# Embedding, attention and routing on one core: the routing tail dealt out among the score pairs of the first pass, four embedding slots inside the second

## The chip, the cores and the metric

The kernel runs on one core of one Trainium2 chip. The metric is the device time of one execution in microseconds. Three executions of the kernel before took 1571.16, 1573.96 and 1579.8 us, median 1573.96 us. A further execution was profiled.

## What is computed

Eight batches of 512 tokens pass through one transformer layer, in fp32. Cut to what matters:

```
xb   = 2*pi * x[..., None] * freq_bands                 # 576 values x 6 bands per token
h    = einsum(concat(sin(xb), cos(xb)), W)              # embedding, 6912 features to 192
q, k, v = split(h @ w_qkv.T + b_qkv)                    # 12 heads of 16
a    = softmax(q k^T / 4) v                             # 512 x 512 scores per head
h1   = layernorm(h + a @ w_proj.T + b_proj)
probs = softmax(h1 @ gate_w.T); top 2 of 8 experts, places by a running count, at most 1280 each
y    = experts (RMS norm, silu(g)*u, w2) on the rows so placed
out  = layernorm(h1 + weighted sum of each token's two rows)
```

## The kernel before

Three parts follow one another: `tok_attention` (embedding, attention, and the tail: projection, layer norm, routing and the scatter of the rows), `experts`, and `combine`. The change lies in `tok_attention` alone.

The order on each engine is written out by hand, and semaphores join the engines. Each engine runs `attention(i, ...)` once per batch i; batches in the middle are one loop body. While batch i is in attention, batch i+1 (`bt`) is embedded and the tail of batch i-1 is done.

**Embedding.** A batch has 14 steps (`STEPS`) of two slots each, a sine slot and a cosine slot; the last step is half as long, so that 28 slots hold 27 slots' worth. Per step ScalarE rounds x times frequency to whole turns (`turns`, L645, L649), VectorE subtracts (`angle`, L409, L415) and takes the absolute value (L421), ScalarE takes two sines (`features`, L657, L661), and TensorE multiplies each slot by 8 weight tiles (`embed`, L797; the trace shows each product as two, so 16 a slot) into `tokacc` in PSUM.

**One call of attention on TensorE.** Values of batch i (L877, into `tokacc`); tail of batch i-1 in four pieces (projection L819, transposes L810, logits L832, places L839 and L841) with five embedding steps between them (`T_STEPS`); then the first pass, 24 units of scores (L899), whose row maxima VectorE takes (L570), with the other 18 slots between them, one after a unit (`a_slots`); then the second pass, 12 groups of two score units (L927), for which ScalarE takes the exponential (L737), and `weigh` (L914) multiplies by the values. The transposes of the next batch's h and its three query and key products (L810, L856) stand in groups 0, 2, 3 and 6, and the maxima's rows are turned by L863. All units go in turn through two PSUM pairs, `pair0` and `pair1`: a unit waits until what was in its pair has been read.

**Other queues.** h of the next batch leaves `tokacc` by one ScalarE copy (`embedding_leaves`, L674) after the last slot. `normalise` (L444 to L448, VectorE) divides a third of the attention's output by its sums; the last third is done ahead of the tail. SyncE loads x (L338), saves h1 (L342), spreads the maxima (L363) and, after the last score unit of the second pass, issues 24 DMAs (L355) that lay the next batch's q and k parts out in `qx` and `kx`. The last batch has nothing to embed, and its tail of batch i-1 stands in the second pass.

## Time and profile before

| | |
|---|---|
| three runs, median (lowest to highest) | 1573.96 us (1571.16 to 1579.8) |
| the profiled execution, its own time | 1584.42 us |
| its span, first to last instruction | 1582.6 us |
| granted TensorE clock, mean over the span | 0.915 |
| busy: TensorE, weight load, VectorE, ScalarE, GpSimd | 87%, 71%, 59%, 52%, 15% |
| embedding products (L797) | 608.1 us busy |
| all score maxima (L570) | 229.3 us busy, 192 of 1222 ns |

The share of an engine is an average over stages with different limits. `tok_attention` takes the span up to about 1189 us; batches 1 to 6 take about 140 us each, and a batch's time is the distance between two starts of its values (L877): 228.50, 367.87, 507.96, 651.98, 791.35, 935.34, 1072.89 us. Within a batch the first pass is taken here from the values to the first unit of the second pass, the second pass from there to the next values.

### The profile page before, as it was taken

What the parts mean: (1) busy time and instruction counts of PE and PEld (TensorE: products, weight loads), DVE (VectorE), ACT (ScalarE), POOL (GpSimd) and SP (SyncE); (2) the same over time, 40 slices, a digit from 0 to 9 for tenths busy, and PEclk for the clock granted to TensorE, in tenths of its full rate; (3) what the DMA queues carried; (4) which work ended last, traced back from release to release, by engine and by line L of the source; (5) the groups of instructions that cost most, each with busy time, mean ns of one, the idle gap of its engine ahead of it and who ended that gap; (6) DMA issues with size and microseconds to landing.
All of it is one profiled execution on the core that took longest, in us unless ns stands there. A gap on an engine that the chain in (4) does not pass through costs nothing. (4 is left out here: it accounts for less than half of the span.)

```text
span 1582.6 us, 23586 instructions
## 1 busy us (share of the span) xinstructions
PE 1371.4 (87%) x8416; PEld 1117.5 (71%) x8416; DVE 929.4 (59%) x1606; ACT 826.2 (52%) x1270; POOL 232.7 (15%) x244
## 2 busy tenths in 40 slices
PE   7989989988998999899889989985853998999960
PEld 7978739856873985598388649842433998999960
DVE  7335646755764574567467547746563675666645
ACT  6634554565456445544744455461423665666637
POOL 0000002101200120030012003000021235232223
PEclk9979999999999997999999889996776999999985
DMA  8640022004101200410030030004104432332116
GB/s 345 240 60 14 21 38 49 19 21 70 33 20 28 56 20 21 61 42 9 17 66 32 21 57 28 5 1 60 61 31 171 157 103 61 118 117 74 49 32 239
DMA packets 55276, 105.41 MB, mean 67 GB/s; under 512 B 19314, under 2 KB 39904, under 8 KB 53683
## 3 DMA queue, kind: packets, MB, share of 16 engines
q1 hardware_dynamic: 48018, 91.83, 21.5%
q0 software_dynamic: 6912, 12.63, 2.4%
q8 instruction: 33, 0.54, 0.1%
q10 hardware_dynamic: 288, 0.21, 0.0%
q14 instruction: 25, 0.20, 0.0%
HBM read 52.46 MB, written 34.68 MB: 55 GB/s over the span
## 5 line engine op out<-in xcount | busy, mean ns | idle before, releaser
L797 PE MATMUL tokacc<-wk,feat 128*128 128x192 f32 x3456 | 608.1, 332 | 22.1 <-ACT feat L657 21.0
L797 PEld LDWEIGHTS tokacc<-wk,feat 128*128 128x128 f32 x3456 | 563.3, 191 | 59.3 <-issue 34.2
L570 DVE TENSOR_REDUCE mx<-pair 128x2 f32<-128x1024 f32 x192 | 229.3, 1222 | 125.3 <-PE pair L899 120.9
L657 ACT ACTIVATE feat<-early 128x1024 f32<-128x1024 f32 x112 | 114.9, 1026 | 293.9 <-DVE early L409 231.7
L737 ACT ACTIVATE pr<-pair 128x1024 f32<-128x1024 f32 x192 | 185.6, 1043 | 85.3 <-PE pair L927 85.0
L1143 PE MATMUL psG<-zz,w13h 128*128 128x256 f32 x960 | 170.9, 286 | 0.0
L409 DVE SCALAR_TENSOR_TENSOR early<-early,fb,turn 128x1024 f32<-128x1024 f32 x96 | 122.7, 1278 | 38.8 <-ACT turn L645 34.0
L1143 PEld LDWEIGHTS psG<-zz,w13h 128*128 128x128 f32 x960 | 138.4, 192 | 0.0
L927 PEld LDWEIGHTS pair<-qx,kx 49*128 49x128 f32 x384 | 37.4, 206 | 133.2 <-ACT pr L737 77.9
L1143 PE MATMUL psG<-zz,w13l 128*128 128x256 f32 x640 | 129.1, 284 | 0.0
L661 ACT ACTIVATE feat<-turn 128x1024 f32<-128x1024 f32 x112 | 113.4, 1013 | 24.9 <-PE tokacc L797 24.9
L991 POOL TENSOR_SCALAR rstd<-mv 128x4 f32<-128x4 f32 x8 | 6.6, 827 | 811.0 <-DVE mv L473 811.0
L927 PE MATMUL pair<-qx,kx 49*128 49x512 f32 x384 | 96.2, 532 | 33.2 <-ACT pr L737 20.8
L914 PE MATMUL side<-pr,v 128*32 128x512 f32 x768 | 116.3, 665 | 6.3 <-ACT pr L737 5.9
L1353 POOL DMA_INDIRECT pick_out<-ysb,zin x80 | 87.3, 1091 | 229.1 <-DVE ysb L1289 215.9
L899 PE MATMUL pair<-kx,qx 48*128 48x512 f32 x384 | 95.5, 520 | 24.4 <-DMA kx<-low 13.3
L645 ACT ACTIVATE turn<-early,fb 128x1024 int32<-128x1024 f32 x96 | 110.2, 1148 | 3.7
L1143 PEld LDWEIGHTS psG<-zz,w13l 128*128 128x128 f32 x640 | 98.6, 190 | 0.0
L1227 ACT ACTIVATE sg<-psG 128x256 f32<-128x256 f32 x160 | 60.1, 381 | 54.6 <-PE psG L1143 54.0
L1007 POOL DMA_INDIRECT slot_rows<-z,sidx x64 | 68.2, 1066 | 137.4 <-DVEq L545 103.8
L1301 DVE TENSOR_TENSOR av<-sg,psG 128x256 f32<-128x256 f32 x160 | 66.8, 418 | 30.5 <-ACT sg L1227 26.1
L899 PEld LDWEIGHTS pair<-kx,qx 48*128 48x128 f32 x384 | 36.3, 196 | 67.0 <-issue 28.8
(138 smaller groups left out, 1574.7 us busy)
## 6 DMA issues: line engine op xcount, KB each, us to landing
early<-in_x SPq DMA_DIRECT2D x16, 512.0 KB, 3.7
slot_rows<-pr SPq DMA_DIRECT2D x4, 1930.0 KB, 16.4
zin<-slot_rows SPq DMA_DIRECT2D x40, 193.0 KB, 2.4
pick_out<-osb SPq DMA_DIRECT2D x8, 768.0 KB, 19.1
qx<-high SPq DMA_DIRECT2D x64, 96.0 KB, 3.7
kx<-high SPq DMA_DIRECT2D x64, 96.0 KB, 3.4
early<-in_w SPq DMA_DIRECT2D x4, 1536.0 KB, 6.6
w13r<-in_w SPq DMA_DIRECT2D x4, 1536.0 KB, 6.7
```

Of the source, the lines that this page charges most:

```text
L409: nc.vector.scalar_tensor_tensor(out=frac[:, s, :], in0=xt[:, c:c + 2, :].rearrange("p c n -> p (c n)"), scalar=fb[:, f:f + 1], in1=turn[: ...
L570: nc.vector.tensor_reduce(mx[x][:, t, k:k + n + 1:n], p[:, :, :], AX.X, ALU.max, negate=True).then_inc(left[place(i, first_a(i) + u)[0]], 1)
L645: nc.scalar.activation(turn[:, s, :], xt[:, c:c + 2, :].rearrange("p c n -> p (c n)"), ACT.Copy, scale=fb[:, f:f + 1]).then_inc(turn_in, 1)
L657: nc.scalar.activation(feat[:, 2 * e % RING_F, 0:n], frac[:, s, 0:n], ACT.Sin, scale=TWO_PI).then_inc(feat_in, 1)
L661: nc.scalar.activation(feat[:, (2 * e + 1) % RING_F, 0:n], turn[:, s, 0:n].bitcast(F32), ACT.Sin, bias=HALF_PI, scale=-TWO_PI).then_inc(fe ...
L737: nc.scalar.activation(pr[:, n % 2, 2 * j:2 * j + 2, :], p[:, :, :], ACT.Exp, scale=HD ** -0.5).then_inc(left[place(i, u)[0]], 1)
L797: last = nc.tensor.matmul(tokacc[:, t, 0:D], feat[:, slot % RING_F, m * SEQ + t * P:m * SEQ + (t + 1) * P], wk[:, kt, :], start=(slot == 0 ...
L899: last = nc.tensor.matmul(p[:, s, :], qx[rows, j, t * P:(t + 1) * P], kx[rows, j, :], start=True, stop=True)
L914: last = nc.tensor.matmul(side[32 * j:32 * j + 32, 0, :], v[:, t, 4 * q + j, :], pr[:, n % 2, j, :], start=(t == 0), stop=(t == TILES - 1))
L927: last = nc.tensor.matmul(p[:, m, :], kx[rows, j, t * P:(t + 1) * P], qx[rows, j, :], start=True, stop=True)
L1143: last = nc.tensor.matmul(psG[c][:, j, :], w[p][:, k, cols], zz[m % 2][:, k, :], start=(x == 0), stop=(x == 4))
L1353: nc.gpsimd.indirect_dma_start(out=ybuf, out_offset=bass.IndirectOffsetOnAxis(ap=zin[m % NG][:, s, 0:1].bitcast(U32), axis=0), in_=ysb[m % ...
```

## The change

- The values go through the PSUM pairs, not `tokacc`, so that `tokacc` is free for the next embedding as soon as the three products have been read.
- The four tail pieces become units of the first pass, each among the score units (`MID_UNITS`). The first pass goes by twos of units; after each two come one or two embedding slots (`MID_SLOTS`), 24 in all.
- The first four slots of the batch after next stand in groups 8 to 11 of the second pass (`EMBED_AT`). The third product moves from group 6 to group 5.
- `feat` becomes a ring of 7 buffers, in which turns, fractions and features are written in place; `turn` and `frac` go. ScalarE's `make(e)` does the turns of step e+1 and then the features of step e; one step's turns (`turns(nxt, 3)`) stand after group 4 of the second pass, one step's features (`features(nxt, 2)`) at its end, ahead of the last `leave`.
- VectorE takes a two's maxima first, then what was put off (`normed`, `scaled`, the last `normalise`), then the angles of the two before. In the second pass the transposes' copies come ahead of the late maxima.
- q and k parts are spread in three lots of 24 DMAs, each a third as large (32 KB instead of 96), after groups 3, 7 and 11 (`spread_group`). For the last batch ScalarE issues 24 of the 72 itself, ahead of its copy of the values.

The diff, cut:

```diff
+MID_UNITS = (V2 + A24[0:6] + [("t", 0)] + A24[6:11] + [("t", 1)] + A24[11:14] + [("t", 2)] + A24[14:17]
+             + [("t", 3)] + A24[17:])
+FIRST_UNITS = V2 + A24
+MID_SLOTS = [2, 2, 2, 1, 1, 1, 2, 1, 2, 1, 2, 1, 2, 2, 2]
+FIRST_SLOTS = [2, 2, 2, 1, 2, 2, 1, 2, 2, 2, 2, 2, 2]
...
+def steps_made(g, some):
+
+    if not some:
         return []
+    return ([3] if g == 0 else []) + [s // 2 + 2 for s in some if s % 2 == 0]
...
-            def attention(i, bt, nxt, has_tail=True):
+            def attention(i, bt, nxt):
...
                 if bt is not None:
-                    filled_up(sp, i, first_a(i) + A_UNITS + B_UNITS - 1)
-                    spread_parts(bt)
+                    for g in range(QUADS):
+                        filled_up(sp, i, b_unit(i, TILES * g + TILES - 1, 1))
+                        sp.sem_inc(alone, 1)
+                        spread_group(bt, g)
...
+                for g, two, some in twos(i):
+                    coming, later = later, []
+                    for kind, u in two:
+                        if kind == "a":
...
+                            nc.vector.tensor_reduce(mx[x][:, t, k:k + n + 1:n], p[:, :, :], AX.X, ALU.max, negate=True
+                                                    ).then_inc(left[place(i, unit(i, ("a", u)))[0]], 1)
+                        elif kind == "t":
+                            (residual, turned, picked, placed)[u]()
+                            if u < 2:
+                                later.append((normed, scaled)[u])
+                    if g == 1 and not is_first(i):
+                        normalise(i - 1, QUADS - 1)
+                    for part in coming:
+                        part()
+                    made = steps_made(g, some)
+                    for e in coming_steps + (made[0:1] if g == 0 else []):
+                        which, step = step_of(bt, nxt, e + 1)
+                        if which is not None:
+                            angle(which, step)
+                    coming_steps = made[1:] if g == 0 else made
...
+            def make(bt, nxt, e):
+
+                made, ahead = step_of(bt, nxt, e), step_of(bt, nxt, e + 1)
+                if ahead[0] is not None:
+                    turns(*ahead)
+                if made[0] is not None:
+                    features(*made)
...
+            def attention(i, bt, nxt):
+                if is_last(i):
+                    act.wait_ge(low_in, 3 * i + 3)
+                    for g in range(1, QUADS):
+                        for to, w, s, jh, n, src in pieces:
+                            if jh:
+                                first, at = w * 64 + jh * 32 + s * HD, 64 * s + HD * n
+                                act.dma_start(to[at:at + HD, 2 * g + jh, :].bitcast(F32),
+                                              src[first:first + HD, g, :].bitcast(F32)).then_inc(qk_spread[g], 16)
...
+                for g, two, some in twos(i):
+                    for kind, x in two:
+                        if kind == "v":
+                            values(i, x)
+                        elif kind == "a":
+                            first_pass(i, x)
+                        else:
+                            tail[x](i - 1, i)
...
+                    for slot in some:
+                        embed(bt, slot)
...
+                    if n >= EMBED_AT and nxt is not None:
+                        embed(nxt, n - EMBED_AT)
```

How it moves the instructions, at three places. On TensorE, in the loop body, after the values of a middle batch; `wp`, `osb` are the projection's operands, `kx`, `qx` a score unit's. Before:

```order
L819 MATMUL pair<-wp,osb 128x192 x12
L797 MATMUL tokacc<-wk,feat 128x192 x8
L797 MATMUL tokacc<-wk,feat 128x192 x8
L797 MATMUL tokacc<-wk,feat 128x192 x8
L797 MATMUL tokacc<-wk,feat 128x192 x8
L810 MATMUL pair<-cst,h 96x128 x8
```

And now:

```order
L954 MATMUL pair<-kx,qx 128x512 x4
L866 MATMUL tokacc<-wk,early 128x192 x8
L888 MATMUL pair<-wp,osb 128x192 x12
L954 MATMUL pair<-kx,qx 128x512 x2
L866 MATMUL tokacc<-wk,early 128x192 x8
L954 MATMUL pair<-kx,qx 128x512 x4
```

The projection stood first, ahead of two embedding steps; now eight slots and six score units come ahead of it, and one slot follows.

On VectorE, at the end of the loop body's first pass (`mx` the maxima, the pairs of rows after them one step's angle, `hTh` the copy that waits for the transposes of h). Before:

```order
L409 SCALAR_TENSOR_TENSOR early<-early,fb,turn 128x1024
L421 TENSOR_SCALAR turn<-early 128x1024
L570 TENSOR_REDUCE mx<-pair 128x2
L570 TENSOR_REDUCE mx<-pair 128x2
L570 TENSOR_REDUCE mx<-pair 128x2
L576 CAST mrow<-side 4x512
L427 CAST hTh<-tokacc 96x1024
```

And now:

```order
L619 TENSOR_REDUCE mx<-pair 128x2
L619 TENSOR_REDUCE mx<-pair 128x2
L440 SCALAR_TENSOR_TENSOR early<-early,fb 128x1024
L457 TENSOR_SCALAR early<-early 128x1024
L440 SCALAR_TENSOR_TENSOR early<-early,fb 128x1024
L457 TENSOR_SCALAR early<-early 128x1024
L468 CAST hTh<-tokacc 96x1024
```

The last angle stood ahead of the last three maxima; two angles now stand behind the last two.

On ScalarE, at the same place (`early<-early,fb` are turns, the pairs after them sines, `h` the copy that TensorE's transposes wait for, `pr` the exponentials). Now:

```order
L717 ACTIVATE early<-early,fb 128x1024
L728 ACTIVATE early<-early 128x1024
L729 ACTIVATE early<-early 128x1024
L746 ACTIVATE h<-tokacc 128x768
L801 ACT_TABLE_LOAD
L801 ACTIVATE pr<-pair 128x1024
```

Before, the two sines came first and the turns after them, ahead of the same copy; the sines now wait for the angle that stands behind the last maxima.

## Rows read from the trace of the kernel before

**Rows 1.** Windows: first to last us, length, busy of PE, PEld, DVE, ACT, POOL, PEclk.
```profile
97.68:191.96 94.28, 91.91 (x512) 81.71 (x513) 53.50 (x53) 44.65 (x47) 0.00 (x0) 0.95 0.22 40
651.98:754.84 102.86, 96.83 (x568) 86.17 (x564) 69.08 (x107) 47.20 (x56) 15.38 (x13) 0.98 0.21 45
754.84:780.79 25.95, 23.01 (x123) 9.64 (x124) 10.20 (x10) 18.16 (x22) 0.00 (x0) 0.87 0.00 0
780.79:791.35 10.56, 8.73 (x60) 2.30 (x56) 5.50 (x5) 9.24 (x11) 0.00 (x0) 1.00 0.16 19
935.34:1036.30 100.96, 96.45 (x568) 86.10 (x565) 67.22 (x105) 42.80 (x52) 15.38 (x13) 0.98 0.17 33
1072.89:1117.61 44.72, 23.04 (x86) 10.79 (x82) 31.16 (x28) 2.06 (x4) 0.00 (x0) 0.56 0.32 49
```

**Rows 2.** Timeline, PE, batch 3: projection, embedding runs, logits; start, us, idle before.
```profile
513.85 5.84 PE L819 MATMUL pair<-wp,osb 128*128 128x192 f32 x24 [2.96 <-DVE osb L448]
...
526.12 5.47 PE L797 MATMUL tokacc<-wk,feat 128*128 128x192 f32 x32 [1.23 <-ACT feat L657]
...
532.30 5.37 PE L797 MATMUL tokacc<-wk,feat 128*128 128x192 f32 x32
537.50 1.85 PE L832 MATMUL pair<-gw,h1T 96*128 96x8 f32 x16
```

**Rows 3.** Timeline, PE, first pass of batch 3: slots among score units.
```profile
558.34 2.87 PE L797 MATMUL tokacc<-wk,feat 128*128 128x192 f32 x16
...
561.57 2.87 PE L797 MATMUL tokacc<-wk,feat 128*128 128x192 f32 x16
...
565.03 2.87 PE L797 MATMUL tokacc<-wk,feat 128*128 128x192 f32 x16
```

**Rows 4.** Timeline, PE, second pass of batch 2: one group without a wait.
```profile
487.34 0.73 PE L927 MATMUL pair<-qx,kx 49*128 49x512 f32 x4
...
489.00 0.50 PE L927 MATMUL pair<-qx,kx 49*128 49x512 f32 x2
```

**Rows 5.** Windows: the same stretch of batch 3, with its low clock.
```profile
610.81:641.40 30.59, 27.71 (x122) 11.47 (x122) 10.19 (x10) 18.14 (x22) 0.00 (x0) 0.72 0.00 0
```

**Rows 6.** Timeline, all engines, batch 3: from the first pass to the second.
```profile
609.68 0.50 PE L899 MATMUL pair<-kx,qx 48*128 48x512 f32 x2 [0.52 <-DVE mx L570]
...
610.81 0.49 PE L927 MATMUL pair<-qx,kx 49*128 49x512 f32 x2 [0.63 <-DVE mx L570]
610.97 0.79 ACT L674 ACTIVATE h<-tokacc 128x768 f32<-128x768 f32 x1
...
612.37 1.08 PE L810 MATMUL tokacc<-cst,h 128*96 128x128 f32 x8
```

**Rows 7.** Groups of instructions, DVE: busy, mean ns of one, idle before.
```profile
L570 DVE TENSOR_REDUCE mx<-pair 128x2 f32<-128x1024 f32 x192 | 229.3, 1222 | 125.3 <-PE pair L899 120.9 <-DVE sidx L543 1.2
L409 DVE SCALAR_TENSOR_TENSOR early<-early,fb,turn 128x1024 f32<-128x1024 f32 x96 | 122.7, 1278 | 38.8 <-ACT turn L645 34.0 <-issue 3.0 <-DVE run L520 1.8
L446 DVE RECIPROCAL den<-den 128x512 f32<-128x512 f32 x24 | 80.5, 3353 | 0.8
L421 DVE TENSOR_SCALAR turn<-early 128x1024 int32<-128x1024 int32 x112 | 75.6, 675 | 3.9
```

**Rows 8.** Window: the tail's picks on DVE, batch 2's.
```profile
539.39:542.53 3.14, 3.14 (x20) 3.14 (x20) 2.59 (x21) 0.00 (x0) 0.00 (x0) 1.00 0.00 0
```

**Rows 9.** Groups of instructions, ACT: sines, turns.
```profile
L657 ACT ACTIVATE feat<-early 128x1024 f32<-128x1024 f32 x112 | 114.9, 1026 | 293.9 <-DVE early L409 231.7 <-DVE early L415 55.5 <-PE tokacc L797 6.5
L645 ACT ACTIVATE turn<-early,fb 128x1024 int32<-128x1024 f32 x96 | 110.2, 1148 | 3.7
```

**Rows 10.** Timeline, SP: first and last rows of 24 DMA issues of batch 3.
```profile
505.43 0.56 SPq L355 DMA_DIRECT2D qx<-high  x1
...
520.67 0.59 SPq L355 DMA_DIRECT2D kx<-low  x1
```

**Rows 11.** Timeline, PE: the first score unit of the last batch.
```profile
1089.14 1.22 PE L899 MATMUL pair<-kx,qx 48*128 48x512 f32 x4 [13.31 <-DMA kx<-low]
```

More of the change, by code:

```diff
@@ new lines, with is_first, is_last, units_of @@
+MID_SLOTS = [2, 2, 2, 1, 1, 1, 2, 1, 2, 1, 2, 1, 2, 2, 2]
+FIRST_SLOTS = [2, 2, 2, 1, 2, 2, 1, 2, 2, 2, 2, 2, 2]
+LATE_TAIL = [2, 4, 6, 8]
+H_AT = 0
+QK_STEPS = {2: 0, 3: 1, 5: 2}
+LATE_ROWS_AT = 1
+EMBED_AT = NPV - B_SLOTS
+def is_first(i):
+    return isinstance(i, int) and i == 0
+def is_last(i):
+    return isinstance(i, int) and i == BATCHES - 1
+def units_of(i):
+    return FIRST_UNITS if is_first(i) or is_last(i) else MID_UNITS
+def twos(i):
+    units, slots = units_of(i), FIRST_SLOTS if is_first(i) else MID_SLOTS
+    at = B_SLOTS
+    for g in range(len(units) // 2):
+        some = [] if is_last(i) else list(range(at, at + slots[g]))
+        at += len(some)
+        yield g, units[2 * g:2 * g + 2], some
@@ L120, in first_a @@
[L120 to L135 removed]
+    before = 0 if is_first(i) else (len(FIRST_UNITS) + B_UNITS) // 2 + (len(MID_UNITS) + B_UNITS) // 2 * (i - 1)
@@ L138, with tail_unit @@
+    return u % 2, before + u // 2
+def b_unit(i, n, s=0):
+    tails = sum(n >= at for at in LATE_TAIL) if is_last(i) else 0
+    return len(units_of(i)) + 2 * n + s + tails
+def tail_unit(j, i, x):
+    if isinstance(j, int) and j == BATCHES - 1:
+        return len(MID_UNITS) + B_UNITS + x
+    if is_last(i):
+        return b_unit(i, LATE_TAIL[x]) - 1
+    return unit(i, ("t", x))
 C_ID, C_UP, C_ONE, C_IOTA, C_MASK, C_HPI, C_NHALF, C_DST = 0, 128, 256, 384, 392, 394, 395, 399
@@ L449, in normalise, with tail @@
                 dve.wait_ge(onorm_in, i * QUADS + q + 1)
-            def tail(j, i, units, between):
+            def tail(j, i):
                 steps = [0]
@@ L620, in _ @@
             dve.wait_ge(preset, PRESETS)
-            angle(1, 0)
+            for e in range(3):
+                angle(1, e)
             transposed(0)
-            for g in range(3):
+            for g in range(QUADS):
                 rest(0, g)
-            attention(0, 1, 2, has_tail=False)
+            fraction(1, 3)
+            size(1, 3)
+            attention(0, 1, 2)
             with dve.Fori(1, BATCHES - 2) as i:
@@ L630, in _ @@
             normalise(BATCHES - 1, QUADS - 1)
-            tail(BATCHES - 1, BATCHES - 1, range(UNITS, UNITS + TAIL_UNITS), lambda x: None)
+            for part in tail(BATCHES - 1, BATCHES - 1):
+                part()
         @block.scalar
@@ L753, in attention @@
                     groups(0, NPV)
+                if nxt is not None:
+                    features(nxt, 2)
                 leave(QUADS - 1)
@@ L758, in _ @@
             act.wait_ge(fband_in, 16)
-            for e in range(RING_T):
-                turns(0, e)
+            turns(0, 0)
             act.wait_ge(const_in, 16)
             for e in range(STEPS):
-                features(0, e)
+                make(0, 1, e)
                 if e == 6:
@@ L864, in maxima_rows, with values @@
                 last.then_inc(done, 1)
-            def attention(i, bt, has_tail=True):
-                last_one = isinstance(i, int) and i == BATCHES - 1
-                def gap(x):
-                    for e in T_STEPS[x]:
-                        if bt is not None:
-                            embed(bt, 2 * e)
-                            embed(bt, 2 * e + 1)
-                pe.wait_ge(low_in, 3 * i + 3)
-                for t in range(TILES):
+            def values(i, x):
+                p = pair_free(i, unit(i, ("v", x)))
+                for t in range(2 * x, 2 * x + 2):
@@ new lines, in first_pass @@
+            def first_pass(i, u):
+                j, t = u // TILES, u % TILES
+                if u % (2 * TILES) == 0:
+                    pe.wait_ge(qk_spread[j // 2], 16 * 24 * (i + 1))
+                p = pair_free(i, unit(i, ("a", u)))
+                for s in range(2):
+                    rows = slice(64 * s, 64 * s + 3 * HD)
+                    last = nc.tensor.matmul(p[:, s, :], qx[rows, j, t * P:(t + 1) * P], kx[rows, j, :],
+                                            start=True, stop=True)
+                last.then_inc(full, 1)
@@ new lines, in attention @@
+            def attention(i, bt, nxt):
+                for g, two, some in twos(i):
+                    for kind, x in two:
+                        if kind == "v":
[4 more added lines that the diff above has]
+                            tail[x](i - 1, i)
+                    if ("a", 19) in two:
+                        has_left(pe, i, unit(i, ("a", TILES * EARLY - 2)))
+                        has_left(pe, i, unit(i, ("a", TILES * EARLY - 1)))
+                        maxima_rows(0, mrow_full)
+                    for slot in some:
+                        embed(bt, slot)
```

523 lines of the change are left out of this document (231 added, 292 removed).

## The prediction

> **What bounds the kernel now.** I read the windows by stage first, then TensorE's timeline within them, then the groups of VectorE and ScalarE. The window of a middle batch's first pass lasts 102.86 us, and TensorE is busy for 96.83 of it, VectorE for 69.08, ScalarE for 47.20 [rows 1]: TensorE's own work sets this stage, and what can be won is its waits. The largest stands at its head: the projection waits 2.96 us for the last third of the attention's output to be divided, and a run of embedding waits 1.23 us for a sine [rows 2]. The second pass is another case. In its first eight groups (25.95 us) TensorE is busy for 23.01 us and ScalarE for 18.16; in its last four (10.56 us) ScalarE for 9.24 and TensorE for 8.73 [rows 1]. A group without a wait takes TensorE 489.00 - 487.34 = 1.66 us [rows 4], so the last four and one `weigh` more (1.0) need 7.6 of those 10.6 us. There TensorE has 3 us to spare, in each batch. The change puts embedding into this space and takes the waits out of the first pass. What it moves must therefore be costed stage by stage: the first pass falls, the second rises.
>
> **Unit costs.** Two slots in a run take 537.50 - 532.30 = 5.20 us, so a slot 2.60 [rows 2]. One unit and a slot take 561.57 - 558.34 = 3.23, two units and a slot 565.03 - 561.57 = 3.46 [rows 3]. So a further unit costs 0.23, and going from slots to units and back 3.23 - 2.60 - 0.23 = 0.40.
>
> **First pass of a middle batch.** Before: 27 slots' worth x 2.60 = 70.2, 24 units x 0.23 = 5.5, 18 changes x 0.40 = 7.2; the other 20.0 of the 102.86 us are the values, the four tail pieces, the maxima's rows, and waits. Now: 23 slots' worth (four are gone to the second pass) = 59.8, the units 5.5, 15 changes = 6.0, and the 20.0 less the waits that go: 2.96 and 1.23 [rows 2], and 0.52 and 0.63 where the last units waited for maxima [rows 6], because two short slots now stand between. The projection itself took 5.84 us for 24 products, where 32 of the same width take 5.20 [rows 2], and the stretch has a PEclk of 0.98 [rows 1]: it ran partly at 1.2 GHz behind its wait. At the run's rate it would take 3.9; between 0 and 1.9 is won, and I take 1.5, since nothing stands ahead of it now. That is 59.8 + 5.5 + 6.0 + 14.7 - 1.5 = 84.5.
>
> Cover: the division that TensorE waited for now has eight slots and six units ahead of the projection. VectorE's share of a two is two maxima and an angle, 2 x 1.22 + 1.28 + 0.68 = 4.4 us [rows 7], against 2 x 2.60 + 0.46 + 0.40 = 6.1 for a two with two slots but only 3.5 for one with a single slot. Five tail pieces of VectorE stand in or behind just those short twos, the picks alone 3.14 us [rows 8], ahead of the maxima that free the pair. Picks, one maximum and latency end 4.4 us after the logits, while TensorE has a unit, a slot and a unit, 3.5: about 0.9 late; the residual's two some 0.5 late and the two after it 1.0. I take 2.4 us of such lag. It can't be below 0, and the excess of every short two without any slack carried over comes to about 6. First pass: 86.9, so -15.9.
>
> **Second pass.** The last four groups become 4 x (1.66 + 2.60 + 0.20) + 1.0 = 18.8 instead of 10.56, that is +8.3; ScalarE's 9.24 us are hidden there. (The 0.20 is half a change; 0 or 0.40 would move it by 0.8.) The first eight groups lose in two ways. First, `turns(nxt, 3)` adds 1.15 us to ScalarE [rows 9]. Second, h comes late. Before, the transposes start 612.37 - 609.68 = 2.7 us after the last unit of the first pass [rows 6]. Now ScalarE must take two sines ahead of the copy of h, these wait for an angle, and the angle stands behind the last two maxima: 2 x 1.22 + 1.28 + 0.68 + 2 x 1.03 + 0.79 = 7.2 us after that unit [rows 6, 7, 9]. TensorE has two half slots and the two first units of the second pass in the meantime, 2.60 + 0.40 + 0.46 = 3.5 us, and then stands for 3.8. Relative to the first unit of the second pass the transposes come 4.4 us in, not 612.37 - 610.81 = 1.6: +2.9 us, and the first exponentials as much later. Neither is below 0, and if later waits swallow the delay they cost nothing; above, both in full. I take both in full, since ScalarE, the engine delayed, sets most of these groups: 25.95 + 4.0 = 30.0. Second pass: +12.3.
>
> A middle batch thus gains 15.9 - 12.3 = 3.6 us; with the bounds above, from 0 (all the lag) to 6.0 (none), and up to 10 if nothing at the turn counts. For batches 1 to 5: **-18 us**.
>
> **The ends.** Batch 0: its first four slots of batch 1 move ahead of its values and cost the same there; its first pass of 94.28 us [rows 1] holds the same 24 units and loses 10 changes (4.0) and about 3 us of waits for sines, but the second pass grows by 12.3: **+5.3**. Batch 6: no batch after next, so nothing is late at the turn and nothing is added to the second pass; its first pass falls from 100.96 [rows 1] to some 86, with two angles fewer to lag behind: **-15**. Batch 7: its first unit waited 13.31 us for the q and k parts [rows 11]. 24 issues take SyncE 520.67 + 0.59 - 505.43 = 15.8 us, 0.66 each [rows 10]. Now ScalarE issues as many ahead of its copy of the values, so that the pair comes free about 17 us after the values start instead of 16.25 (1089.14 - 1072.89): +0.8. And the division (a reciprocal of 3.35 [rows 7] and two operations on 512 columns, put at 0.7 each) stood in that wait; now it stands behind the first two maxima of a pass that VectorE sets, 31.16 us busy of 44.72 [rows 1]: +4.8. Together **+5.6**.
>
> The Trainium skill (DMA: Bandwidth & Descriptors, Issuing engines are not separate DMA queues) says that issuing from several engines only saves the time to initiate a DMA, which is usually small beside the transfer. By that the 24 issues on ScalarE would cost nearly nothing and batch 7 would win some 13 us more, 1539 in all; the measured 0.66 us each [rows 10] is not small when 24 stand in a row, and I go by it.
>
> SyncE's 72 issues a batch take 72 x 0.66 = 48 us of about 137 [rows 10]. The last lot starts in group 11 and ends some 20 us into the first pass, where its units come after 50: hidden. If each issue took three times as long, it would not be.
>
> **Sum.** -18 + 5.3 - 15 + 5.6 = -22.1 on the profiled execution's own 1584.42 us, 1562.3. That execution lies 10.5 us above the median of the three runs, 1573.96; taken from the median, **1552 us**.
>
> **Rivals.**
> *The clock at the turn (slower than before).* After the short waits at the turn the first eight groups run partly at 1.2 GHz: PEclk 0.87 in 25.95 us, 6.7 us at that level, and in another batch 0.72 in 30.59, 17.1 us [rows 1, 5]. 10.4 us more of it cost 4.6 there. Now TensorE stands for 3.8 us in one piece ahead of the same groups, and what follows them is no longer bound by ScalarE. If in batches 0 to 5 the low level reaches into the embedding of groups 8 to 11, each loses the 4.6 and, of 18.8 us at half rate, some 4 more: 6 x 8.6 = +52, so 1604. It decides from 22.1 / 6 = 3.7 us a batch, that is some 8 us more at 1.2 GHz than now. Against it: the low stretch before ended in every batch within the first eight groups (the last four show 1.00 [rows 1]). The Trainium skill (TensorE: Matmul & The Clock Gate, Why this matters for your kernels) warns of such gaps between bursts of products; here it speaks against the change, which closes the gap at the projection but widens the one at the turn.
> *VectorE sets the first pass (no change).* If no slack carries over, the lag is 6 us in each of seven batches, not 2.4: +25, 1577. For it: five short twos with a tail piece in them; against it: 69.08 us busy of 102.86 [rows 1], 80% of the new length.
> *Nothing late at the turn (faster still).* If the later waits of the first eight groups absorb both delays, 6 x 4.0 = -24: 1528, and without the lag 14 us less still.
> *The slots' space isn't there.* If what ScalarE does besides (a leave, the two sines at the end) made the last four groups no shorter with slots than their sum, 7 us more in six batches: 1590. The sines stand behind the last exponential, so I fold this into the first rival's chance.
>
> **Chances.** A measurement of this kernel tells about 0.5% from no change, 7.9 us. My case, 1540 to 1565: 0.54. Nothing late, about 1528: 0.14. VectorE, 1566 to 1581: 0.17. Clock or space, above 1582: 0.15. So faster 0.68, same 0.17, slower 0.15. The range from 1530 to 1582 leaves out the slower rivals and the far end of the third, about 0.2. My own case alone is 1540 to 1565.
>
> **What would show it.** In the profile after: a middle first pass of 86 to 89 us without a wait ahead of the projection, and waits of under 1 us for maxima after the picks and the residual; at the turn TensorE waiting some 4 us for the copy of h, the copy behind two sines; groups 8 to 11 of about 4.5 us each at full clock; batch 7's first unit still about 17 us after its values, behind ScalarE's issues; no wait for `qx` or `kx` elsewhere. Batch periods of 136 to 138 us. The prediction is wrong if first passes stay above 95 us, if the second pass goes over 53 us, or if TensorE stands for features in the first pass.

## The result and the profile after

The changed kernel takes **1523.88 us** (median; 1523.26 to 1524.99 in 4 runs). Beside it the kernel before took 1572.8 us (median of 4 runs), so the ratio is 0.9681, 95% interval 0.9662 to 0.97: faster by 3.2%. The forecast was 1552 us with a range of 1530 to 1582: the direction was right, the time lies 6 us below the range. The profiled execution has a span of 1521.7 us.

Stage by stage (us, from the first product of one stage to the first of the next; before as in the profiled execution, batches 3 and 5 less the 4.6 that their long stretch at 1.2 GHz cost [rows 5]):

| stretch | before | after | change | forecast |
|---|---|---|---|---|
| up to the values of batch 1 | 228.5 | 229.9 | +1.4 | +5.3 |
| batches 1 to 5 together | 697.6 | 656.8 | -40.8 | -18 |
| of one: first pass | 102.9 | 84.3 | -18.6 | -15.9 |
| of one: groups 0 to 7 | 25.95 | 27.3 to 28.4 | +1.4 to +2.4 | +4.0 |
| of one: groups 8 to 11 | 10.56 | 19.4 | +8.8 | +8.3 |
| batch 6 | 137.6 | 116.9 | -20.7 | -15 |
| batch 7 | 86.0 | 94.5 | +8.5 | +5.6 |

The changes add up to -51.6 us; the median is 50.1 us below the 1573.96 that the forecast started from. These are the windows of the changed kernel (first to last us, length, busy of PE, PEld, DVE, ACT, POOL, PEclk), to be held against [rows 1]: a middle first pass, groups 0 to 7, groups 8 to 11, groups 0 to 7 of another batch and of batch 6, then batch 7's first pass and its groups 0 to 7 with the tail.

```profile
492.89:577.13 84.24, 82.39 (x504) 74.08 (x500) 63.43 (x102) 40.59 (x51) 13.10 (x13) 1.00 0.15 42
577.13:604.47 27.34, 22.65 (x123) 10.06 (x123) 8.57 (x12) 21.28 (x25) 0.00 (x0) 0.88 0.05 11
604.47:623.83 19.36, 18.95 (x125) 12.45 (x121) 11.21 (x9) 11.80 (x13) 0.00 (x0) 1.00 0.22 52
708.11:736.42 28.31, 23.62 (x123) 10.24 (x122) 8.56 (x12) 21.27 (x25) 0.00 (x0) 0.82 0.05 11
970.75:993.49 22.74, 19.99 (x125) 8.59 (x124) 5.44 (x8) 18.48 (x22) 0.00 (x0) 1.00 0.06 15
1003.57:1053.47 49.90, 23.04 (x85) 10.94 (x81) 31.13 (x28) 2.05 (x4) 0.00 (x0) 0.54 0.14 32
1053.47:1086.27 32.80, 28.62 (x148) 14.54 (x149) 11.45 (x43) 17.75 (x25) 3.26 (x5) 0.76 0.20 73
```

TensorE's idle time in a middle first pass fell from 6.0 us to 1.9, and groups 8 to 11 are now full (18.95 of 19.36 us busy). Groups 0 to 7 of batch 6 stand out: 22.74 us at a PEclk of 1.00, where batches 0 to 5 need 27 to 29 at 0.82 to 0.88. Batch 6 runs the same groups on TensorE, but has no batch after next, so ScalarE has no sines ahead of its copy of h there, and no `turns(nxt, 3)`.

TensorE's timeline in batch 3 (start, us, idle before): the projection, the longest wait for a maximum, and the turn to the second pass.

```profile
516.46 4.06 PE L888 MATMUL pair<-wp,osb 128*128 128x192 f32 x24
...
551.15 0.49 PE L954 MATMUL pair<-kx,qx 48*128 48x512 f32 x2 [1.10 <-DVE mx L619]
...
577.13 0.74 PE L995 MATMUL pair<-qx,kx 49*128 49x512 f32 x4
581.37 1.94 PE L879 MATMUL tokacc<-cst,h 128*96 128x128 f32 x8 [3.50 <-ACT h L746]
...
588.98 0.74 PE L927 MATMUL tokacc<-hTh,wqh 97*128 97x512 f32 x2
```

The projection no longer waits and takes 4.06 us instead of 5.84 [rows 2]. The picks make a unit wait 1.10 us. At the turn the transposes start 4.24 us after the first unit, behind a wait of 3.50 us. The 8 transposes then take 1.94 us where they took 1.08 [rows 6]: the granted clock is 0.50 in them, 1.2 GHz instead of 2.4. ScalarE's rows of the same stretch show the chain that had been forecast, the copy of h behind two sines that wait for VectorE; the last row is an exponential that waits for its score unit:

```profile
578.61 1.06 ACT L728 ACTIVATE early<-early 128x1024 f32<-128x1024 f32 x1 [3.00 <-DVE early L457]
579.58 1.04 ACT L729 ACTIVATE early<-early 128x1024 f32<-128x1024 f32 x1
580.52 0.79 ACT L746 ACTIVATE h<-tokacc 128x768 f32<-128x768 f32 x1
581.33 1.28 ACT L801 ACT_TABLE_LOAD   x1
582.62 3.85 ACT L801 ACTIVATE pr<-pair 128x1024 f32<-128x1024 f32 x4
588.86 1.94 ACT L801 ACTIVATE pr<-pair 128x1024 f32<-128x1024 f32 x2 [2.38 <-PE pair L995]
```

### The profile page after: what moved, and what is told of

The parts are those of the page before. It is cut to its first block and busy times, and to the rows that moved or that the text cites. A ratio compares the mean times of both kernels' runs of the same rounds, so it can differ in the third digit from the quotient of the medians.

```text
span 1521.7 us, 23794 instructions
## 1 busy us (share of the span) xinstructions
PE 1330.8 (87%) x8416; PEld 1100.2 (72%) x8416; DVE 919.5 (60%) x1606; ACT 816.9 (54%) x1270; POOL 217.9 (14%) x244
## 3 DMA queue, kind: packets, MB, share of 16 engines
q1 hardware_dynamic: 58770, 91.06, 19.3%
## 5 line engine op out<-in xcount | busy, mean ns | idle before, releaser
L866 PE MATMUL tokacc<-wk,early 128*128 128x192 f32 x3456 | 599.1, 331 | 11.9 <-ACT early L728 10.4
L866 PEld LDWEIGHTS tokacc<-wk,early 128*128 128x128 f32 x3456 | 561.6, 191 | 49.2 <-issue 35.7
L728 ACT ACTIVATE early<-early 128x1024 f32<-128x1024 f32 x112 | 114.5, 1022 | 188.5 <-DVE early L457 188.1
L440 DVE SCALAR_TENSOR_TENSOR early<-early,fb 128x1024 f32<-128x1024 f32 x96 | 122.6, 1277 | 110.9 <-ACT early L717 109.5
L717 ACT ACTIVATE early<-early,fb 128x1024 int32<-128x1024 f32 x96 | 109.7, 1144 | 97.6 <-PE tokacc L866 92.6
L954 PE MATMUL pair<-kx,qx 48*128 48x512 f32 x384 | 88.0, 501 | 37.3 <-DVE mx L619 23.7
L729 ACT ACTIVATE early<-early 128x1024 f32<-128x1024 f32 x112 | 113.2, 1011 | 0.0
L982 PE MATMUL side<-pr,v 128*32 128x512 f32 x768 | 111.9, 649 | 1.5 <-ACT pr L801 1.2
L1056 POOL TENSOR_SCALAR rstd<-mv 128x4 f32<-128x4 f32 x8 | 1.9, 232 | 719.6 <-DVE mv L519 719.6
L995 PE MATMUL pair<-qx,kx 49*128 49x512 f32 x384 | 89.1, 512 | 15.6 <-ACT pr L801 12.5
L478 DVE TENSOR_TENSOR low<-tokacc,high 128x512 fp32r<-128x512 f32 x24 | 16.6, 692 | 119.0 <-ACT high L762 119.0
```

The costliest lines, as they stand in the source:

```text
L440: nc.vector.scalar_tensor_tensor(out=feat[:, a, :], in0=xt[:, c:c + 2, :].rearrange("p c n -> p (c n)"), scalar=fb[:, f:f + 1], in1=feat[: ...
L717: nc.scalar.activation(feat[:, a, :].bitcast(I32), xt[:, c:c + 2, :].rearrange("p c n -> p (c n)"), ACT.Copy, scale=fb[:, f:f + 1]).then_i ...
L728: nc.scalar.activation(feat[:, a, 0:n], feat[:, a, 0:n], ACT.Sin, scale=TWO_PI).then_inc(feat_in, 1)
L729: nc.scalar.activation(feat[:, b, 0:n], feat[:, b, 0:n], ACT.Sin, bias=HALF_PI, scale=-TWO_PI).then_inc(feat_in, 1)
L866: last = nc.tensor.matmul(tokacc[:, t, 0:D], feat[:, slot % RING_F, m * SEQ + t * P:m * SEQ + (t + 1) * P], wk[:, kt, :], start=(slot == 0 ...
L954: last = nc.tensor.matmul(p[:, s, :], qx[rows, j, t * P:(t + 1) * P], kx[rows, j, :], start=True, stop=True)
```

## Experiments

Ten kernels ran. Each time is a median, its ratio is that to the kernel before on the same chip; stages are read from the profiled execution. "The version with angles first" is the second run below; it is the base of the runs that say so, and the others edit the changed kernel. Single batches are read from one execution each, and stretches at 1.2 GHz differ between batches with the same instructions, so small differences in a single batch tell little.

**The turn: angles first.** Two runs move VectorE's angle ahead of the maxima, in every two or (`e2_angle_first`) in the last two of the pass alone.

```diff
+ (angles of coming_steps)        # every two, or only g == last
  for kind, u in two: ... tensor_reduce(mx ...)
- (angles of coming_steps)
```

> In the last two of each first pass alone VectorE makes the angle ahead of the two maxima, so that the sines stand ready before the last slot ends and h can be copied at once. The wait of 3.5 us for h and, if the clock follows it, the 6.8 to 10.2 us at 1.2 GHz behind it go. Theory A (the wait at the turn is what sets groups 0 to 7, as batch 6 suggests, which has no such wait, no stretch at 1.2 GHz and takes 22.7 us there): 22.7 to 24 us instead of 27.3 to 28.6 in batches 0 to 5, so 20 to 28 us less, 1496 to 1504. Theory B (the delay had been absorbed already, and turns(nxt, 3) and the sines on ScalarE set these groups): 1.4 us in each of six batches at most, 1515 to 1524. Rival C: the maxima that are now later hold up the second pass's first units, no gain: 1520 to 1528.

Measured: 1496.85 us, ratio 0.9497 (0.9459 to 0.9536), as theory A has it.

> VectorE makes the angle ahead of the maxima in every two of the first pass, as before the change, not in the last alone. At the turn this is the same as the angle first there. Within the first pass theory A (the maxima first are what kept the forecast lag of 2.4 us a batch away): the maxima come up to 1.95 us later in the short twos, first passes of 86 to 90 us instead of 84.2, so 10 to 35 us more than with the angle first at the turn alone. Theory B (there was slack in any case, 80% of the pass is VectorE's): first passes of 84 to 85 us and the time of the angle first at the turn, within 5 us.

Measured: **1490.14 us**, ratio 0.945 (0.9417 to 0.9483). The first passes are theory B's; the time lies 6.7 us below the run with the angle first at the turn alone, where theory B allowed 5. Windows of one batch with angles first everywhere, first pass, groups 0 to 7 and 8 to 11:

```profile
477.14:561.49 84.35, 82.53 (x504) 74.06 (x501) 65.78 (x104) 42.05 (x53) 11.97 (x13) 1.00 0.14 42
561.49:584.14 22.65, 20.06 (x124) 8.64 (x124) 6.69 (x10) 19.32 (x23) 0.00 (x0) 1.00 0.06 14
584.14:603.49 19.35, 18.96 (x125) 12.44 (x121) 11.22 (x9) 11.79 (x13) 0.00 (x0) 1.00 0.22 52
```

TensorE's rows at that turn, with the transposes 0.97 us after the first unit:

```profile
561.49 0.74 PE L1001 MATMUL pair<-qx,kx 49*128 49x512 f32 x4
562.46 1.08 PE L885 MATMUL tokacc<-cst,h 128*96 128x128 f32 x8 [0.24 <-ACT h L752]
564.80 0.50 PE L1001 MATMUL pair<-qx,kx 49*128 49x512 f32 x2 [1.26 <-ACT pr L807]
```

The first pass is the same with angles first as with maxima first (84.35 and 84.24; TensorE waits 1.8 us for maxima in three places in both). What the order of the maxima decides is the turn alone: without the wait for h, groups 0 to 7 take 22.65 us at full clock. So "score maxima first" costs the change 34 us (1523.9 - 1490.1) and buys nothing in the first pass. With the angle first in the last two alone, three of the batches 0 to 5 took 22.8 us, and three 24.3 to 24.4 with a short stretch at 1.2 GHz in them.

**The turn: sines late.** ScalarE copies h at once and makes the two sines behind the exponentials of group 8.

```diff
- make(bt, nxt, e)
+ turns(nxt, 2) if e == STEPS + 1 and nxt is not None else make(bt, nxt, e)
...
+ if nxt is not None and n == 2 * TILES: features(nxt, 1)
```

> ScalarE takes the two sines of the next batch's second step out of the turn: it copies h as soon as the last slot ends, and makes these sines only after the exponentials of group 8, where it has time. Besides the wait for h this takes 2.06 us of ScalarE out of groups 0 to 7. Theory A (the wait sets these groups): the same as with the angle first, 1496 to 1504, since ScalarE has time there. Theory B (ScalarE's work sets them): 2.06 us a batch more are won than with the angle first, some 12 us. Rival C: the sines are late for the slots of groups 10 and 11 and TensorE waits there, some 1 to 2 us a batch back.

Measured: 1532.53 us, ratio 0.9736 (0.9691 to 0.978): a miss. The gain of theory A did not come; the median is 8.6 us above the change's, though the two intervals touch. It is nearest to rival C, but by another mechanism. Groups 0 to 7 fell to some 24.3 us in five of the batches 0 to 5 (in batch 3 TensorE waits 0.2 us for h, and 3.4 us at 1.2 GHz stay), but groups 8 to 11 rose from 19.4 to some 22.0 and more. ScalarE's rows behind group 8:

```profile
608.93 1.28 ACT L728 ACT_TABLE_LOAD   x1
610.22 1.06 ACT L728 ACTIVATE early<-early 128x1024 f32<-128x1024 f32 x1
611.19 1.04 ACT L729 ACTIVATE early<-early 128x1024 f32<-128x1024 f32 x1
612.25 1.28 ACT L804 ACT_TABLE_LOAD   x1
613.54 3.77 ACT L804 ACTIVATE pr<-pair 128x1024 f32<-128x1024 f32 x4
```

Sines among exponentials need the table of functions changed there and back, two loads of 1.28 us, and TensorE waits for the exponentials behind them (1.92 us, at 614.62). The Trainium skill (ScalarE: Activation LUTs, What ACT_TABLE_LOAD costs) gives 1.28 us for a load and 1.38 us of drain with it; here the load agrees, but no drain shows: the load starts 0.02 us behind the copy ahead of it (608.31 + 0.60) and the sine 0.01 us behind the load, so the switch cost 1.3.

**The turn: VectorE's order.** The copy of the late maxima stands ahead of the transposes' copies again, as before the change.

```diff
+ dve.wait_ge(mlate_full, i + 1); tensor_copy(mrow[1] ...)
  transposed(bt); rest(bt, 0)
- dve.wait_ge(mlate_full, i + 1); tensor_copy(mrow[1] ...)
```

> VectorE's order at the turn as before the change: the copy of the late maxima (L644) ahead of the copies of the transposes (L468, L470) and of the first rest (L478). In the changed kernel the transposes start 4.24 us after the first unit of the second pass, 2.6 later than before, but group 8 starts only 1.4 us later; 2.6 + 1.15 us had been forecast to stay. Theory A: VectorE's new order absorbs the difference, because hTl no longer stands behind the late copy. Then the copies come some 1 to 2 us later here, the products with them, and groups 0 to 7 of batches 0 to 5 take 28.5 to 30 us instead of 27.3 to 28.6: 1531 to 1536 us in all. Theory B: ScalarE or TensorE has the slack there and the order is worth nothing: 1522 to 1526.

Measured: 1541.28 us, ratio 0.9768 (0.972 to 0.9816): theory A by its stage, and 5 us above its range in time (single runs from 1533.8 to 1545.4). VectorE's rows, and TensorE's first product:

```profile
591.32 0.68 DVE L641 CAST mrow<-side 4x512 fp32r<-4x512 f32 x1 [6.70 <-PE side L934]
591.93 1.20 DVE L468 CAST hTh<-tokacc 96x1024 fp32r<-96x1024 f32 x1
593.16 1.22 DVE L470 TENSOR_TENSOR hTl<-tokacc,hTh 96x1024 fp32r<-96x1024 f32 x1
```

```profile
594.43 0.74 PE L927 MATMUL tokacc<-hTh,wqh 97*128 97x512 f32 x2 [0.40 <-DVE hTl L470]
```

Transposes start 4.23 us after the first unit, as in the change, but products 13.27 instead of 11.85. Groups 0 to 7 take 28.8 to 30.4 us in five of the batches 0 to 5 (33.4 in one, where 20.5 us ran at 1.2 GHz), and in batch 6, where nothing is late, 27.3 us with 10.2 at 1.2 GHz instead of 22.7 with none.

**No slots in the second pass.** On the version with angles first, the four slots go back to the first pass.

```diff
-B_SLOTS = 4
+B_SLOTS = 0
-MID_SLOTS = [2, 2, 2, 1, 1, 1, 2, 1, 2, 1, 2, 1, 2, 2, 2]
+MID_SLOTS = [2, 2, 2, 2, 2, 2, 2, 1, 2, 1, 2, 2, 2, 2, 2]
-FIRST_SLOTS = [2, 2, 2, 1, 2, 2, 1, 2, 2, 2, 2, 2, 2]
+FIRST_SLOTS = [2, 2, 2, 2, 2, 2, 2, 2, 3, 3, 2, 2, 2]
```

(`turns(nxt, 3)`, `features(nxt, 2)` and the fraction and size of step 3 move to the first pass with them.)

> Base: the version with angles first (1490.1, groups 0 to 7 in 22.7 us, groups 8 to 11 in 19.4). Here no slot is embedded in the second pass: the four slots of groups 8 to 11 go back to the first pass, whose twos take 28 slots, and the turn and the sines of the fourth and third step go with them. Theory A (the slots lie in time that ScalarE leaves there): groups 8 to 11 fall to some 10.5 us as before the change (-8.9), groups 0 to 7 by at most 1.15, the first pass rises by 4 x 2.60 = 10.4: +1.5 a batch at most for five batches, batch 0 the same, 1490 to 1499 in all; so embedding in the second pass is a small part of the change's gain. Theory B (it is the main gain): +3.6 a batch or more, 1511 and above. Rival C: with 28 slots in one pass TensorE outruns the features and waits for sines, the clock falls: 1510 and above, with waits for features in the first pass.

Measured: 1509.7 us, ratio 0.9575 (0.9548 to 0.9601), 19.6 us more than its base: between theories A and B, and neither says where. Windows of batch 2 (first pass, groups 0 to 7, groups 8 to 11), and TensorE's first unit of batch 0:

```profile
357.25:450.62 93.37, 92.29 (x568) 84.31 (x564) 67.70 (x106) 46.45 (x56) 12.49 (x13) 1.00 0.15 44
450.62:473.20 22.58, 19.91 (x123) 8.56 (x123) 6.69 (x10) 18.41 (x22) 0.00 (x0) 1.00 0.06 13
473.20:483.30 10.10, 8.66 (x61) 2.31 (x57) 9.24 (x7) 8.77 (x10) 0.00 (x0) 1.00 0.22 52
```

```profile
113.45 1.22 PE L948 MATMUL pair<-kx,qx 48*128 48x512 f32 x4 [12.42 <-SPq L386]
```

An undisturbed middle batch takes 126.1 us without slots in the second pass and 126.4 with them: four slots shorten the first pass by 9.0 and lengthen groups 8 to 11 by 9.3. Of the 3 us that TensorE had to spare there by the prediction it is idle for 1.4 (10.10 - 8.66), and nothing of it is won. The 19.6 us come from elsewhere. 11.7 lie at the ends: batch 6 has four slots more in its first pass and none fewer in its second (9.3), and up to the values of batch 1, where four slots went, the time is 2.4 longer and not shorter, since they no longer fill the time in which SyncE issues the first q and k parts (the first unit waits 12.42 us, and 13.7 us of batch 0's first pass run at 1.2 GHz). Some 8 lie in groups 0 to 7 of batches 1, 4 and 5, which ran 10.2, 6.8 and 3.4 us at 1.2 GHz; the same groups of batches 2 and 3 ran at full clock.

**The projection's place.** On the version with angles first, the projection stands four units earlier, in the second two behind the values.

```diff
-MID_UNITS = (V2 + A24[0:6] + [("t", 0)] + A24[6:11]
+MID_UNITS = (V2 + A24[0:2] + [("t", 0)] + A24[2:11]
```

> On the version with angles first (1490.1, middle first passes 84.35 us without a wait ahead of the projection): the projection stands in the second two behind the values, ahead of the third score unit, not the seventh, so it follows the division of the last third closely (VectorE needs two maxima, 2.44 us, and 4.8 for the division behind the first units, TensorE has 0.9 + 0.4 + 5.2 us of units and slots). Theory A (what the tail's place among the pairs buys is the wait ahead of the projection and the clock behind it): TensorE waits 1.5 to 2.5 us for the division there, in batches 1 to 6, and with a stretch of some 3.4 us at 1.2 GHz behind it each first pass takes 3 to 4.5 us more: 1508 to 1517. Theory B (the wait alone, no stretch): 1.5 to 2.5 us more each, 1499 to 1505. Rival C (later waits of the pass go in exchange, since VectorE has its division behind it sooner): 1488 to 1493.

Measured: 1529.07 us, ratio 0.9699 (0.9658 to 0.9741): the wait of theory A, and a price above all three. TensorE's row, and the windows of that batch's first pass and groups 0 to 7:

```profile
505.19 4.16 PE L894 MATMUL pair<-wp,osb 128*128 128x192 f32 x24 [2.52 <-DVE osb L489]
```

```profile
488.46:575.55 87.09, 82.50 (x505) 73.99 (x501) 65.88 (x104) 42.04 (x53) 11.98 (x13) 1.00 0.14 41
575.55:600.89 25.34, 23.04 (x123) 9.83 (x122) 6.69 (x10) 19.39 (x23) 0.00 (x0) 0.87 0.05 12
```

The wait of 2.52 us makes each first pass 2.7 us longer. The first pass itself stays at full clock in five batches of six, and the stretches at 1.2 GHz come at the turn: groups 0 to 7 of batches 2, 3, 5 and 6 take 25.3 to 27.1 us with 6.8 to 10.2 us at 1.2 GHz, those of batches 1 and 4 22.7 with none. So the cover of the projection is worth some 39 us here: 16.5 in the first passes for the wait alone (6 x 2.7), most of the rest in stretches at 1.2 GHz of the profiled execution.

**Turns behind the sines**, on the changed kernel:

```diff
-turns(*ahead); features(*made)
+features(*made); turns(*ahead)
```

> On the changed kernel: ScalarE makes the sines of a step first and the turn of the next step behind them, so turns are formed no longer ahead. Theory A: within the first pass the turns are some 2.1 us later for VectorE, which has maxima to do first, so first passes stay within 84 to 85.5 us; at the turn the copy of h and VectorE's last angle come some 1 to 2 us later, with more time at 1.2 GHz: +1 to 4 us in each of six batches, 1530 to 1548. Theory B: the sines fall behind in the short twos, TensorE stands for features in the first pass and falls to 1.2 GHz there: first passes of 88 us and more, 1550 and above.

Measured: 1551.82 us, ratio 0.9844 (0.9816 to 0.9873): theory A, 4 us beyond its upper end. Theory B would fit the time, but not its sign: TensorE waits for no feature in batches 1 to 6. First passes take 85.8 us (+1.5), groups 0 to 7 28.2 to 31.2, and the stretch ahead of batch 0's values, most of it embedding, grew by 9.6 (117.6 instead of 108.0). The waits of TensorE from the first pass of batch 3 to its group 7 (total, times, longest):

```profile
PE tokacc L879 <- ACT h L746: 4.5, 1, 4.5
PE pair L954 <- DVE mx L619: 2.2, 4, 1.1
```

**The last batch.** All on the version with angles first, where the last first pass takes 49.82 us and groups 0 to 7 31.91. In the change ScalarE's 24 DMA issues fill 15.8 us ahead of its copy of the values, for which TensorE waits:

```profile
1003.70 0.60 ACTq L771 DMA_DIRECT2D qx<-high  x1
...
1018.84 0.61 ACTq L771 DMA_DIRECT2D kx<-low  x1
1019.50 0.87 ACT L778 ACTIVATE v<-pair 128x384 f32<-128x384 f32 x2 [15.20 <-issue]
```

```profile
1020.13 1.22 PE L954 MATMUL pair<-kx,qx 48*128 48x512 f32 x4 [13.63 <-ACT v L778]
```

```diff
  for g, two, some in twos(i):
      (copies of the values)
+     if is_last(i) and g == 0: (the 24 DMAs)      # e8, e78
...
+ if g == 0 and is_last(i): normalise(i - 1, QUADS - 1)   # e7, e78: ahead of the maxima, not at g == 1
```

> On the version with angles first (1490.1): in the last batch ScalarE copies the values before it issues its 24 DMAs, not behind them. Theory A (the issues, 0.66 us each in a row, hold the pair of banks): the first unit comes some 5 us after the values start instead of 16.5, the first pass takes 38 to 40 us instead of 49.8, 1478 to 1480 in all. Theory B (issues cost nearly nothing, something else holds the first unit): no difference. Rival C: the parts that ScalarE issues land late for units 8 or 16, which wait there: half the gain, 1483 to 1486.

Measured: 1477.44 us, ratio 0.9368 (0.9334 to 0.9402): theory A. The first unit starts 2.9 us after the values (973.17) instead of 16.5, and the pass takes 35.9 us:

```profile
976.03 0.50 PE L960 MATMUL pair<-kx,qx 48*128 48x512 f32 x2
```

The waits for q and k parts that rival C names do not appear; TensorE waits for maxima alone.

> On the version with angles first: in the last batch the division of the last third of batch 6 stands ahead of the maxima, not behind the first two; ScalarE's issues stay ahead of its copy of the values. Theory A (the forecast's term: the division lay in the wait for the first unit, and behind the maxima it costs its full 4.8 us in a pass that VectorE sets): the last first pass takes 45 us instead of 49.8, 1485.5 in all. Theory B (VectorE has slack there): 49 to 50 us, no change.

Measured: 1495.28 us, ratio 0.9482 (0.9433 to 0.9532): no gain, though its step is theory A's. The windows of the last first pass and of its groups 0 to 7:

```profile
978.35:1023.40 45.05, 22.42 (x84) 10.73 (x81) 31.16 (x28) 2.06 (x4) 0.00 (x0) 0.58 0.15 35
1023.40:1059.01 35.61, 31.91 (x148) 16.14 (x149) 11.22 (x44) 17.85 (x25) 3.26 (x5) 0.66 0.19 68
```

The first pass falls by 4.8 us as forecast, but the next window rises by 3.7: it has 4.5 us more of TensorE busy time for the same products, at a PEclk of 0.66 instead of 0.80. Another 4.7 us lie in groups 0 to 7 of batches 0, 5 and 6, each of which ran 3.4 us at 1.2 GHz in this execution, with instructions that this edit leaves as they were. Why the clock fell there is not shown.

> On the version with angles first: the values copied before the DMAs are issued, as in the run above, and the division of the last third of the batch before (4.8 us of VectorE) ahead of the last batch's maxima instead of behind the first two. Theory A (VectorE sets this pass and the division lies in the time before the first unit): 2 to 4.8 us less than with the values first alone, 1474 to 1478. Theory B: the division comes free only after the first units are there (it waits for ScalarE's last copy of that third) and delays the maxima by as much as it did: no further gain, 1478 to 1480.

Measured: **1474.88 us**, ratio 0.9354 (0.9326 to 0.9382): theory A by its stage, for the last first pass takes 33.3 us instead of 35.9. The times themselves (1473.3 to 1476.6, and 1476.5 to 1478.4 with the values first alone) hardly part. This version beats both kernels, by 6.5% and 3.2%.

## Why the prediction went wrong

**Direction right; first pass: the mechanism right, one term too large.** The waits that were to go are gone, and the projection takes 4.06 us for the forecast 3.9, with seven slots ahead of it in the trace and not the eight that the order of instructions and the prediction count. None of the three signs of a wrong prediction appeared: first passes stay far below 95 us, the second passes of batches 1 to 5 take 46.7 to 47.7, and TensorE waits for no feature in a first pass. But a first pass takes 84.2 us where 86.9 had been forecast, and each of these batches 130.9 to 132.0 where 136 to 138 had. The waits for maxima come to 1.8 us, for the 2.4 of the lag. Slots, units and changes were priced rightly: in the trace after they take 71.4 us for the sum's 71.3, and a second slot between units adds 5.40 - 2.80 = 2.60 us:

```profile
507.69 5.47 PE L866 MATMUL tokacc<-wk,early 128*128 128x192 f32 x32
513.09 0.73 PE L954 MATMUL pair<-kx,qx 48*128 48x512 f32 x4
...
520.88 2.87 PE L866 MATMUL tokacc<-wk,early 128*128 128x192 f32 x16
523.68 0.50 PE L954 MATMUL pair<-kx,qx 48*128 48x512 f32 x2
```

What failed is the remainder, 14.7 - 1.5 = 13.2 us for the values, the tail pieces and the maxima's rows. In the trace after these take 11.0 (values 2.76, projection 3.99, transposes 0.97, logits 1.78, places 0.46, rows 1.00). The 20.0 had not been read from rows; it was what the other terms left of the window before. There slots, units and changes take 84.2 us and not the sum's 82.9, and a second wait for a sine, 0.68 us, was not taken out. Four slots fewer shorten the pass by 9.0 and not by 10.4, in part because waits for maxima come back: 1.1 us in one place with 28 slots, 1.8 in three with 24. Of the 22 us by which batches 1 to 5 beat the forecast, 13 lie in the first passes, 11 in groups 0 to 7, and groups 8 to 11 give 3 back.

**The step that failed at the turn: "I take both in full".** The wait at the turn came as forecast (3.5 us against 3.8, transposes at 4.24 us against 4.4). But its cost to groups 0 to 7 was put at 4.0 us, 2.9 for h and 1.15 for `turns(nxt, 3)`, on the argument that ScalarE sets them and every exponential comes as much later. It cost 1.4 to 2.6. ScalarE has room there: it waits 2.38 us for a score unit at 588.86. On the version with angles first, groups 0 to 7 take 22.65 us with these turns and 22.58 without (the run without slots in the second pass), so the turns cost 0.1 there, not 1.15. The other part is an item of the change that was given no price: VectorE takes the transposes' copies ahead of the late maxima now. Before, hTl stood behind that copy, and the products waited for it, 10.04 us after the first unit (754.84), although h was early. Rows of the kernel before, batch 4, VectorE's and TensorE's:

```profile
761.76 0.68 DVE L576 CAST mrow<-side 4x512 fp32r<-4x512 f32 x1 [5.84 <-PE side L863]
762.37 1.20 DVE L427 CAST hTh<-tokacc 96x1024 fp32r<-96x1024 f32 x1
763.61 1.22 DVE L429 TENSOR_TENSOR hTl<-tokacc,hTh 96x1024 fp32r<-96x1024 f32 x1
```

```profile
764.88 0.74 PE L856 MATMUL tokacc<-hTh,wqh 97*128 97x512 f32 x2 [0.35 <-DVE hTl L429]
```

The changed kernel's copies, batch 3, start as soon as the transposes are there:

```profile
583.35 1.22 DVE L468 CAST hTh<-tokacc 96x1024 fp32r<-96x1024 f32 x1 [2.75 <-PE tokacc L879]
584.60 1.22 DVE L470 TENSOR_TENSOR hTl<-tokacc,hTh 96x1024 fp32r<-96x1024 f32 x1
```

There the products come after 11.85 us and no longer wait for hTl; the delay of h is partly paid from this. With the order undone, groups 0 to 7 take 28.8 to 30.4 us in five batches, around the forecast 30.0; with more time at 1.2 GHz in some of them, how much of this is order and how much clock is not parted. The same omission explains more than half of batch 6's miss (-20.7 for -15): its groups 0 to 7 fell from 25.9 to 22.7 us, and the 6.8 us at 1.2 GHz in its second pass went; with the order undone they are 27.3 with 10.2.

**Second pass, groups 8 to 11: the size right, the reason wrong.** 19.4 us against 18.8. But the argument that the change wins by using TensorE's spare time there falls: in a middle batch the slots cost as much as they save. What they buy in the run that took them out is the head of the program, and groups 0 to 7 of three batches at full clock; why the clock falls in these three is not shown.

**Batch 0: the same two places.** Up to the values of batch 1 the change is +1.4 us for +5.3. Batch 0's first pass lost 20.2 us (94.28 to 74.04) where the sum has 17.4, four slots and 7.0, and the 10.2 us that it had run at 1.2 GHz went with them; its turn cost 2.6 for 4.0.

**Batch 7: mechanism right, size short.** +0.8 for the issues was 0.3 (16.56 us instead of 16.25), +4.8 for the division was 4.8 in its pass by the run that moved it. The remaining 3.3 us lie in the second pass, where 22.3 us ran at 1.2 GHz instead of 12.0; the version with angles first has 0.7 of them and 12.5 us at 1.2 GHz. The sentence on the Trainium skill (DMA: Bandwidth & Descriptors, Issuing engines are not separate DMA queues), by which the issues cost nearly nothing, is answered by the run with the values first: 24 issues in a row held the pass up by 13 us.

**The rivals.** "Nothing late at the turn" is nearest in time, 1528, but not in mechanism: h is late, and without that 27 to 34 us more are won. "The clock at the turn" did not decide the sign: batches 0 to 5 ran 6.8 or 10.2 us at 1.2 GHz behind the wait, where before it was 6.8, in batches 3 and 5 17.1 [rows 5], and it never reached groups 8 to 11 (PEclk 1.00). Its place was right, though: with angles first everywhere the wait goes, and the stretch with it. The Trainium skill (TensorE: Matmul & The Clock Gate, Why this matters for your kernels) warns of such gaps, and this pair of runs agrees (a wait of 3.5 us with 6.8 or 10.2 us at 1.2 GHz behind it, against 0.24 us with none). But the gap isn't all of it: before the change the same groups ran 6.8 us or more at 1.2 GHz in every batch, and in batches 0 to 5 no wait there is longer than 0.72 us. "VectorE sets the first pass" fell with angles first at 84.35 us. "The slots' space isn't there" did not come as 7 us more in groups 8 to 11 (19.4 for the sum's 18.8), though it was right that the space wins nothing; its sum has a slip, for 6 x 7 on 1552 is 1594, not 1590.

**What the parts of the change are worth, by runs:** cover of the projection among the pairs, some 39 us for its last four units on the version with angles first; turns a step ahead, 28 (1551.8 - 1523.9), 9.6 of it ahead of batch 0's values; the transposes' copies ahead of the late maxima, 17 by the medians and 10 to 22 by single runs; embedding in the second pass, 20 on the version with angles first, none of it in an undisturbed middle batch; maxima first, a loss of 34; the issues ahead of ScalarE's copy of the values, a loss of 13. They don't add up, since each shifts the turns.

## What to carry to other kernels

Where one engine's own work sets a stage, look for the short waits at the border between stages before moving work about: here a 3.5 us wait, with the stretch at 1.2 GHz behind it, cost 4.7 to 5.7 us a batch. When a delay is forecast, follow it through the order on every engine to the next shared wait, and give each reordered instruction of the diff a price, since one that frees the same consumer can pay for the delay. Read from rows what a sum only leaves over: here that term was 2.2 us a batch too large. Keep the functions of one table together on ScalarE, and put a run of DMA issues behind whatever its engine owes to others.

## What was not expected of the hardware

- A stretch at 1.2 GHz need not stand behind the longest wait, and it came without a long one. With the projection early, TensorE waited 2.52 us in the first passes, which stayed at full clock in five batches of six, and the second passes of four batches had 6.8 to 10.2 us at 1.2 GHz that they have not without that wait. But with VectorE's old order batch 6 had 10.2 us in groups 0 to 7 where no wait was longer than 1.3, and with the division first batches 0, 5 and 6 had 3.4 us each there, with the instructions of the version with angles first, which has none. What decides between such batches is open and was not tried.
- Moving two sines between exponentials costs two loads of 1.28 us besides the sines; TensorE paid 2.7 us of it in batches where the last four groups ran at full clock (21.9 to 22.0 instead of 19.3 or 19.4).
- ScalarE issues a DMA of 16 partitions in 0.66 us (24 from 1003.70 to 1019.45), as SyncE does [rows 10], and its next instruction stands for all of it.
